# A decoder layer: causal self scores of four heads at once in four row groups and four banks

**Profile.** One profiled execution on the slowest core, in us unless ns is written; L12 is line 12 of the kernel. 1 busy time (PEld: TensorE's weight loads), 2 busy tenths in 40 slices (PEclk: granted clock), 3 DMA queues, 4 the chain that ended last, 5 costly groups with the idle time before them and its releaser, 6 DMA issues. The chain is left out here.

```text
span 253.1 us, 5041 instructions; the slowest of 8 cores (247.2 to 253.1 us)
## 1 busy us (share of the span) xinstructions
PE 212.3 (84%) x1770; PEld 173.8 (69%) x1770; DVE 189.1 (75%) x407; ACT 149.9 (59%) x445; POOL 103.8 (41%) x201
## 2 busy tenths in 40 slices
PE   0789548997999999995999998887979797996774
PEld 0689336776788778883888786775856675785653
DVE  2349776868789877685586787866887958989986
ACT  3228346675766547566496778698688646652400
POOL 1210015321333322216545647964999447112810
PEclk9979959999799999999799999999996579999979
DMA  5993000000000000029100005500000000000002
GB/s 150 265 317 122 0 0 1 4 0 3 0 3 1 0 3 1 4 20 330 47 0 3 1 3 169 168 0 3 4 0 3 0 0 0 3 0 3 0 1 83
DMA packets 8648, 10.84 MB, mean 43 GB/s; under 512 B 1584, under 2 KB 6448, under 8 KB 8624
## 3 DMA queue, kind: packets, MB, share of 16 engines
q1 hardware_dynamic: 8624, 10.52, 14.0%
HBM read 10.00 MB, written 0.52 MB: 42 GB/s over the span
## 5 line engine op out<-in xcount | busy, mean ns | idle before, releaser
L353 POOL TENSOR_SCALAR s_prob<-s_prob,s_rden 128x128 f32<-128x128 f32 x32 | 14.8, 463 | 78.7 <-DVE s_rden L551 78.4
L954 POOL TENSOR_SCALAR x_prob<-x_prob,x_rden 128x256 f32<-128x256 f32 x64 | 30.1, 482 | 20.7 <-DVE x_rden L1149 20.7
L1053 ACT ACTIVATE x_prob<-score,x_nmax 128x256 f32<-128x256 f32 x44 | 20.6, 482 | 6.9 <-DVE x_nmax L1144 6.7
L1287 PE MATMUL turned<-ident,x_prob 128*128 128x128 f32 x128 | 22.2, 303 | 0.0
L613 PE MATMUL pair<-s_xt_hi,s_wqk_hi 128*128 128x256 f32 x56 | 17.5, 313 | 4.3 <-DVE s_xt_lo L502 3.2
L1287 PEld LDWEIGHTS turned<-ident,x_prob 128*128 128x128 f32 x128 | 15.3, 152 | 5.7 <-issue 2.9
L398 ACT ACTIVATE s_qk_biased<-pair,s_bias_qk 128x256 f32<-128x256 f32 x28 | 11.8, 474 | 9.4 <-PE pair L615 9.4
L355 POOL TENSOR_SCALAR s_prob<-s_prob,s_rden 128x256 f32<-128x256 f32 x32 | 16.7, 521 | 0.0
L1144 DVE TENSOR_REDUCE x_nmax<-score 128x2 f32<-128x512 f32 x22 | 15.0, 681 | 2.3 <-PE pair L1271 1.2
L694 PE MATMUL turned<-ident,s_prob 128*128 128x128 f32 x96 | 16.4, 290 | 0.0
L614 PE MATMUL pair<-s_xt_lo,s_wqk_hi 128*128 128x256 f32 x56 | 16.2, 290 | 0.0
(11 more groups left out here) (232 smaller groups left out, 766.1 us busy)
## 6 DMA issues: line engine op xcount, KB each, us to landing
f_w_in<-f_w SPq DMA_DIRECT2D x2, 1024.0 KB, 6.3
s_stage<-a_w_qk SPq DMA_DIRECT2D x3, 512.0 KB, 8.1
s_v_tok<-a_w_v SPq DMA_DIRECT2D x2, 512.0 KB, 8.5
x<-x SPq DMA_DIRECT2D x2, 256.0 KB, 7.0
x<-a_w_qk SPq DMA_DIRECT2D x1, 512.0 KB, 4.2
x<-a_w_o SPq DMA_DIRECT2D x1, 512.0 KB, 11.8
s_stage<-a_w_o SPq DMA_DIRECT2D x1, 512.0 KB, 10.0
x_prob<-c_w_k SPq DMA_DIRECT2D x1, 512.0 KB, 6.6
```

The source lines that it names most:

```text
L353: nc.gpsimd.tensor_scalar(pr[:, 0:P], pr[:, 0:P], rden[:, h % 4, 0:1], 1.0, ALU.mult, ALU.mult)
L954: last = nc.gpsimd.tensor_scalar(pr, pr, rden[:, h % 4, q:q + 1], 1.0, ALU.mult, ALU.mult)
L1053: last = nc.scalar.activation(prob[:, t % 4, at], s_bank(b, t)[:, at], ACT.Exp, bias=nmax[:, t % 4, q:q + 1], accum_out=den[:, t % 4, q:q ...
L1287: last = nc.tensor.transpose(t_bank[h % 2][:, T * k + P * q:T * k + P * q + P], prob[:, h % 4, T * q + P * k:T * q + P * k + P], ident[:, :])
```

**Old kernel.**

| what | value |
|---|---|
| median of 3 runs | 254.69 us (253.16 to 254.76) |
| the profiled execution's own time | 254.93 us |
| span of its slowest core (core 2) | 253.1 us |
| spans of the eight cores | 247.2 to 253.1 us |
| TensorE busy | 212.3 us (84%) |
| VectorE busy | 189.1 us (75%) |
| ScalarE busy | 149.9 us (59%) |
| GpSimd busy | 103.8 us (41%) |

**Reference program.**

```python
proj = x @ W_in.T + b_in
q = proj[..., :i1].reshape(b, t, H, KD).transpose(0, 2, 1, 3)
...
q = _rope(q, sin, cos)
k = _rope(k, sin, cos)
att = jnp.einsum('bhqd,bhkd->bhqk', q, k) * jnp.asarray(scale, x.dtype)
mask = jnp.tril(jnp.ones((t, t), dtype=bool))
att = jnp.where(mask[None, None], att, jnp.asarray(-jnp.inf, x.dtype))
att = jax.nn.softmax(att, axis=-1)
y = jnp.einsum('bhqk,bhkd->bhqd', att, v)
y = y.transpose(0, 2, 1, 3).reshape(b, t, H * VD)
return y @ W_out.T + b_out
```

**Change tried.** The scores of four heads are computed by one call, `scores_of_four`, in four row groups and four banks: three of before and one of the two banks that held turned probabilities. Turned probabilities have the other one alone, so each head's transposes wait for the copy of the head before. On TensorE the quads stand at the end of steps 3, 7, 11 and 15, and wait for the exponentials of the four heads before; the transposes stand at the end of a step. On VectorE the maxima of the first head of a quad come after the reciprocal, the copy and the low halves of the step; on ScalarE the exponentials of that head come after the high halves. Copies, biases and value copies are shifted by one step or redistributed (ScalarE copies heads with h % 3 != 2, 11 of 16 as before), and cross attention waits for the banks by other counts.

```diff
...
-    pj, t_bank, y_bank, o_bank = core.pair[0], core.turned, core.y, core.out
-    score_banks = [core.score[0], core.pair[1], core.score[1]]
-    first_pj = [pj, t_bank[0], t_bank[1], pj]
-
-    def s_bank(b, h):
-        return score_banks[(16 * b + h) % 3]
+    pj, t_bank, y_bank, o_bank = core.pair[0], core.turned[0], core.y, core.out
+    s_bank = [core.score[0], core.pair[1], core.score[1], core.turned[1]]
+    first_pj = [pj, t_bank, o_bank, pj]
+    first_v_banks = [y_bank, o_bank, pj, pj]
...
-    V_STEPS = {1: [(0, 0), (0, 1)], 3: [(0, 2)], 5: [(0, 3)], 15: [(1, 0)], 17: [(1, 1)], 21: [(1, 2)], 23: [(1, 3)]}
-    V_COPY_STEPS = {2: [(0, 0), (0, 1)], 3: [(0, 2)], 5: [(0, 3)], 15: [(1, 0)], 17: [(1, 1)], 21: [(1, 2)],
-                    23: [(1, 3)]}
-
-    BIASED_BEFORE_V = {(0, 1): 5, (0, 2): 6, (0, 3): 7, (1, 0): 12, (1, 1): 13, (1, 2): 15, (1, 3): 16}
-
-    V_BEFORE_QK = {5: 2, 6: 3, 7: 4, 12: 5, 13: 6, 15: 7}
+    V_STEPS = {3: [(0, 0), (0, 1), (0, 2)], 5: [(0, 3)], 15: [(1, 0)], 17: [(1, 1)], 21: [(1, 2)], 23: [(1, 3)]}
+
+    BIASED_BEFORE_V = {(0, 1): 3, (0, 2): 6, (0, 3): 7, (1, 0): 12, (1, 1): 13, (1, 2): 15, (1, 3): 16}
+
+    V_BEFORE_QK = {6: 3, 7: 4, 12: 5, 13: 6, 15: 7}
...
     WO_HI, WO_LO = 5, 6
-    ROPE = 3
-
-    DRAIN = V_LAG + 2
+    DRAIN = V_LAG + 3
...
-        return ROPE <= (h + C_LAG) % 16 < ROPE + 11
+        return h % 16 % 3 != 2
...
             at = slice(512 * (c // 2), 512 * (c // 2) + 512)
-            bank = pj if b or c else y_bank
+            bank = pj if b else first_v_banks[c]
             nc.scalar.copy(v_tok[:, c % 2, at], bank[:, :]).then_inc(v_done.sem, 1)
+
+        def exponentials(b, h, first):
+
+            act.wait_ge(nmax3_done.sem, nmax3_done.after(b, h + 1))
+            if h >= 4 or not first:
+                act.wait_ge(t_ready.sem, t_ready.after(b, h - 3))
+            sc, pr = s_bank[h % 4], prob[:, h % 4, :]
+            nc.scalar.activation(pr[:, 0:P], sc[:, 0:P], ACT.Exp, bias=nmax3[:, h % 4, 0:1],
+                                 accum_out=den[:, h % 4, 0:1])
+            act.wait_ge(nmax_done.sem, nmax_done.after(b, h + 1))
+            nc.scalar.activation(pr[:, P:TRI], sc[:, P:TRI], ACT.Exp, bias=nmax[:, h % 4, 0:1],
+                                 accum_out=den[:, h % 4, 1:2]).then_inc(exp_done.sem, 1)
...
                 act.wait_ge(t_ready.sem, t_ready.after(b, h + 1))
-                nc.scalar.copy(prob_t[:, h % 4, :], t_bank[h % 2][:, 0:TRI]).then_inc(pt_act_done.sem, 1)
+                nc.scalar.copy(prob_t[:, h % 4, :], t_bank[:, 0:TRI]).then_inc(pt_act_done.sem, 1)
+            if live and t % 4 == 0:
+                for n in due(16 * b + t, 2):
+                    half_hi(n)
             if live:
-                act.wait_ge(nmax3_done.sem, nmax3_done.after(b, t + 1))
-                if t >= 4 or not first:
-                    act.wait_ge(t_ready.sem, t_ready.after(b, t - 3))
-                sc, pr = s_bank(b, t), prob[:, t % 4, :]
-                nc.scalar.activation(pr[:, 0:P], sc[:, 0:P], ACT.Exp, bias=nmax3[:, t % 4, 0:1],
-                                     accum_out=den[:, t % 4, 0:1])
-                act.wait_ge(nmax_done.sem, nmax_done.after(b, t + 1))
-                nc.scalar.activation(pr[:, P:TRI], sc[:, P:TRI], ACT.Exp, bias=nmax[:, t % 4, 0:1],
-                                     accum_out=den[:, t % 4, 1:2]).then_inc(exp_done.sem, 1)
-            h = t - V_LAG
+                exponentials(b, t, first)
+            if live and t % 4:
+                for n in due(16 * b + t, 2):
+                    half_hi(n)
+            if live and first and t < 2:
+                half_hi(2 + t)
+            if live and first and t == 1:
+                weights.split_hi(nc, act, 5)
+            if live:
+                for of_batch, c in V_STEPS.get(16 * b + t - 1, ()):
+                    copy_v(of_batch, c)
+                for n in due(16 * b + t, 1):
+                    add_bias(n)
+            h = t - V_LAG - 1
             if h % 2 and (h < 0 and not first or h >= 0 and live):
...
                                      bias=bias_v[:, c % 8:c % 8 + 1]).then_inc(y_hi_done.sem, 1)
-            if live and first and t < 2:
-                half_hi(2 + t)
-            if live and first and t == 1:
-                weights.split_hi(nc, act, 5)
-            if live:
-                for n in due(16 * b + t, 2):
-                    half_hi(n)
-                for of_batch, c in V_COPY_STEPS.get(16 * b + t, ()):
-                    copy_v(of_batch, c)
-                for n in due(16 * b + t, 0):
-                    add_bias(n)
             if live and first and 0 <= t - WO_HI < 2:
...
+        def maxima(b, h):
+
+            dve.wait_ge(s_ready.sem, s_ready.after(b, h + 1))
+            nc.vector.tensor_reduce(nmax3[:, h % 4, :],
+                                    s_bank[h % 4][:, 0:TRI].rearrange("p (n k) -> p n k", k=P),
+                                    axis=AX.X, op=ALU.max, negate=True).then_inc(nmax3_done.sem, 1)
+            dve.wait_ge(nmax3_done.sem, nmax3_done.after(b, h + 1))
+            nc.vector.tensor_reduce(nmax[:, h % 4, :], nmax3[:, h % 4, 1:3], axis=AX.X,
+                                    op=ALU.min).then_inc(nmax_done.sem, 1)
+
         def step(b, t, first, live, more):
-            if live:
-                dve.wait_ge(s_ready.sem, s_ready.after(b, t + 1))
-                nc.vector.tensor_reduce(nmax3[:, t % 4, :],
-                                        s_bank(b, t)[:, 0:TRI].rearrange("p (n k) -> p n k", k=P),
-                                        axis=AX.X, op=ALU.max, negate=True).then_inc(nmax3_done.sem, 1)
-                dve.wait_ge(nmax3_done.sem, nmax3_done.after(b, t + 1))
-                nc.vector.tensor_reduce(nmax[:, t % 4, :], nmax3[:, t % 4, 1:3], axis=AX.X,
-                                        op=ALU.min).then_inc(nmax_done.sem, 1)
+            if live and t % 4:
+                maxima(b, t)
             if t >= 1 and live or t == 0 and not first:
...
                 dve.wait_ge(t_ready.sem, t_ready.after(b, h + 1))
-                nc.vector.tensor_copy(prob_t[:, h % 4, :], t_bank[h % 2][:, 0:TRI]).then_inc(pt_dve_done.sem, 1)
+                nc.vector.tensor_copy(prob_t[:, h % 4, :], t_bank[:, 0:TRI]).then_inc(pt_dve_done.sem, 1)
             if live:
-                for n in due(16 * b + t, 3):
+                for n in due(16 * b + t, 4):
                     half_lo(n)
+            if live and t % 4 == 0:
+                maxima(b, t)
             h = t - V_LAG - 1
...
                 normalise_x(b + 1)
-            if t == V_LAG + 1 and not first:
+            if t == V_LAG + 2 and not first:
                 output(b - 1)
...
             for k in range(KT):
-                last = three((pj if b or c else y_bank)[:, :], (xt_hi[:, k, tok], xt_lo[:, k, tok]),
+                last = three((pj if b else first_v_banks[c])[:, :], (xt_hi[:, k, tok], xt_lo[:, k, tok]),
                              (wv_hi[:, k, at], wv_lo[:, k, at]), k == 0, k == KT - 1)
...
-        def scores_of_two(b, h):
-
-            g = h // NJ
-            if h % NJ == 0:
-                pe.wait_ge(half_lo_done.sem, half_lo_done.after(b, 2 * g + 2))
-            if b or h >= 2:
-                pe.wait_ge(exp_done.sem, exp_done.after(b, h - 1))
-            two = [(slice(32 * (n % NJ), 32 * (n % NJ) + 32), s_bank(b, n)) for n in (h, h + 1)]
-            for _, bank in two:
+        def scores_of_four(b, g):
+
+            pe.wait_ge(half_lo_done.sem, half_lo_done.after(b, 2 * g + 2))
+            if b or g:
+                pe.wait_ge(exp_done.sem, exp_done.after(b, NJ * g))
+            else:
+                pe.wait_ge(qk_biased_done.sem, 3)
+            four = [(slice(32 * j, 32 * j + 32), s_bank[j]) for j in range(NJ)]
+            for _, bank in four:
                 mm(bank[:, 0:TRI], ident_b[:, :], mask_b[:, :], start=True, stop=False)
...
                 for n, (q_part, k_part, half) in enumerate(PRODUCTS):
-                    for rows, bank in two:
+                    for rows, bank in four:
                         last = mm(bank[:, at:at + keys], halves[b][rows, 0, q_part, half, g, tok],
-                                  halves[b][rows, 1, k_part, half, g, 0:keys], start=False, stop=(q == 1 and n == 5))
+                                  halves[b][rows, 1, k_part, half, g, 0:keys], start=False,
+                                  stop=(q == 1 and n == 5))
                         if q == 1 and n == 5:
...
-            if h >= 2 or not first:
-                pe.wait_ge(*copies(b, h - 2))
+            if h or not first:
+                pe.wait_ge(*copies(b, h - 1))
             else:
-                pe.wait_ge(qk_biased_done.sem, h + 2)
+                pe.wait_ge(qk_biased_done.sem, 2)
             for n in range(3):
-                last = nc.tensor.transpose(t_bank[h % 2][:, P * n:P * n + P],
```

(29 more changed lines are left out.)

**Forecast.** The prediction took TensorE to bound self attention: 12.6 us saved at most, less about 6 us for waits, gives a gain of 6.5 us and a forecast of 248.2 us, range 243.5 to 254.5.

**After the run.** Change in run time: +14.1%.

The kernel became slower: 290.62 us (median of 4 runs, 290.24 to 297.3) against 254.72 us. The ratio is 1.141, with a 95% interval of 1.133 to 1.149, which is 36 us. The profiled execution's slowest core had a span of 288.4 us, against 253.1 us before; all eight cores lie between 285.4 and 288.4 us.

What follows compares the result with a forecast made beforehand.

Steps and rivals of the forecast that it cites:

- The quads' products take no longer than a pair's: Self attention scores on TensorE: four row groups start together, so eight quads save 1.57 us each, 12.6 us at most.
- TensorE sets the pace: Self attention, 86 to 104 us: TensorE busy all 18.00 us, so time taken off it shortens the stage until others bind.
- The one bank adds a wait for each copy: Turned probabilities: one bank for two adds a wait for each head's copy, mostly hidden behind projections; no size of its own.
- The bubble at a quad: Self attention, from a quad's last exponential to the next maxima: a third to a half of the 12.6 us saving.
- The forecast's own rival: Engines take turns at eight quads: 2 us bubbles, 16 us against 12.6, 258 us; slower by over 1% had chance 0.08.
- The new orders cost nothing: ScalarE and VectorE orders: the prediction gives no term or size for changing them.
- The rest of the kernel stays as it is: Outside self attention: cross attention and the forward part stay as they are, with no gain or loss counted.

**Why the prediction was wrong.**

The main cause of the measured outcome: the change tightened the hand-offs between the engines in several places at once, and the waits that this makes cost far more than the 13.4 us of TensorE that the quads save. Each of three parts slows the kernel when it is put alone into the old arrangement. One bank for turned probabilities instead of two took it from 254.0 to 277.1 us, 23 us. The new orders of ScalarE and VectorE with the later value projections, with pairs and two banks, gave 274.7 us, 20 us. Quads with the old orders and two banks gave 271.8 us, against 256.5 us for a control that frees the same bank by leaving out the result of the output projection, 14 us net of what the quads save. A fourth part, the transposes behind the projections in TensorE's step, was taken out of the changed kernel: 281.4 instead of 290.6 us, 9 us.

These losses do not add: the first three alone make 57 us, and the change lost 36. Quads and new orders together, with two banks and the transposes first, took 273.2 us, about what either took alone. Taken back one after the other from the changed kernel, the place of the transposes gives 9 us, the second bank 8, the early value projections 5.5, and quads and the other orders together 11, which leaves the 2 us of the control itself. How much belongs to which part thus depends on what stands beside it; that a wait made by one part covers that of another is the likely reason, and was not traced.

- *The quads' products take no longer than a pair's, so 1.57 us go for each quad, 12.6 us in all.* Right at full clock. In the trace the products of four heads took 1.59 us where two heads took 1.57, and a whole quad took 2.33 us where two pairs took 4.00.
- *TensorE sets the pace, so its saved time shortens the stage.* This held only as long as the others could keep it fed. Before, it was busy 18.00 of 18 us between 86 and 104 us; after, 13.52.
- *The one bank adds a wait for each copy, mostly hidden behind projections.* This step failed, and put alone into the kernel before it is the largest miss: priced at next to nothing, it cost 23 us. In the changed kernel a second bank gave 8 us back (281.4 to 273.2, with the transposes first; the detour that frees the bank costs 2 us of its own). With two banks the transposes of a head wait for the copy of two heads before, which is long done. With one they wait for a copy that ScalarE or VectorE makes in the same step, behind what is left of their last step; the trace of the kernel before with one bank shows TensorE waiting 18.1 us (11.9 + 6.2) for copies where the kernel before had none. The projections hide nothing there: each engine works in program order, and they stand behind the transposes and wait as well. In the changed kernel the projections stand ahead, and then everything that needs the transposes is late: putting the transposes first gave 281.4 us, 9 us back.
- *The bubble at a quad takes a third to a half of the saving.* The mechanism was right, the size was not. About six us were allowed for it; quads alone, with the old orders, lost 14 us against their control, so by estimate from the two the waits ate the 13.4 us saved and 14 more, 27 us, or 3.4 us for each of eight quads. The forecast's own rival, three engines that take turns at each quad, had 2 us a quad and 258 us. In the kernel with quads and the old orders four of the eight quads waited for the fourth exponential, 8.6 us in all. At one of them TensorE waited 1.93 us, then VectorE 2.91 us for the quad, ScalarE 4.42 us for VectorE over the same time, and the quad took 3.95 instead of 2.33 us, with its products at a granted clock of 0.50. In the changed kernel this wait is hardly seen: three quads wait 0.30 us each. There the engines are held elsewhere.
- *The new orders cost nothing.* The forecast has no term for them, and this step failed too: with pairs and two banks they cost 20 us. Beside quads they hardly cost more than the old orders (273.2 against 271.8 us), and what they cost there is at the start: the first value projections moved behind a wait of 12.4 us for weights, and putting them back to the place where TensorE is idle gave 5.5 us (273.2 to 267.7 us).
- *The rest of the kernel stays as it is.* Nearly: 31 us of the loss lie before the scores of the last four heads of self attention, which start at 158 us instead of 126. The remaining 4 to 5 us lie behind that and were not traced to a cause.

What is not settled: the best variant with quads tried here took 267.7 us, 11 us above the control of 256.5, and what holds it there was not found; nor were quads tried at the start of a step, where the pairs stood. Which of the new orders makes the 20 us beside pairs is open too. The delay of the values' high parts, VectorE's longest wait at 45.0 us, is not what holds the changed kernel: undoing it alone gave 296.1 us against 290.6, and undoing it with the transposes first gave 281.0 against 281.4, while VectorE waited for the biases instead.

**What to carry to other kernels.**

In a kernel whose engines each run a fixed order and overlap by lags, a buffer taken away or a wait moved one step nearer can cost more than the matmul time that it buys: count for each hand-off how many steps old the thing is that is waited for, before and after, and price every one that falls to the same step. Batching more work behind one wait empties all its buffers at once, so the consumers starve for the length of the batch. A long wait in a list is where idle time shows, and need not be where it comes from; undo it alone before believing it. And measure the parts of a change both ways, each put alone into the old kernel and each taken out of the new one: here the bank was worth 23 us one way and 8 the other.

**What was not expected of the hardware.**

The saved matmuls did not even lower TensorE's busy time by what they should: 212.3 to 209.4 us instead of 13.4 us less. The granted clock was lower too, a mean of 0.899 instead of 0.933 on the slowest cores, and matmuls behind an idle stretch ran at the lower of the two levels, 1.2 GHz. In the changed kernel TensorE waited 2.02 us, started again at 93.24 us at full clock, and from 94.5 to 97.7 us the granted clock (the last figure but two) was 0.50:

```profile
94.50:97.70 3.20, 3.20 (x17) 3.20 (x16) 2.39 (x8) 1.42 (x5) 1.85 (x3) 0.50 0.01 3
```

A 256-column matmul starts every 0.21 us there, where 0.12 us is the distance at full clock. Over these 15 starts that makes, by estimate, 1.4 us more of busy time for the same work; how much of the missing saving is made up of such stretches was not counted. The Trainium skill, "TensorEngine Tiling (Array Packing)", PSUM Bottleneck, warns that after a faster TensorE the evacuation of its banks may bind. The trace does not show that here: ScalarE is busy 52% of the span instead of 59%, VectorE 64% instead of 75%. What grew is the waits around the evacuation.
